# Deformable-convolution hat weights: the second fp16 part as a sum on GpSimd, with two buffers of negative hats

## The chip, the cores and the metric

One Trainium2 chip; the kernel runs on one core. The metric is the device time of one execution in microseconds. The time of the kernel before is the median of three runs.

## The reference

A two-layer "metaformer" on x of shape (16, 64, 16, 16). Layer 0 is a linear attention and a soft mixture of eight small networks; layer 1 is a deformable 3x3 convolution and a top-2 mixture of eight experts. Each is added to its input after a normalisation. What the change touches is the deformable convolution:

```python
out = conv2d(x, offset_w, offset_b)            # 27 channels of each pixel
o1, o2, mask_raw = split(out, 3, axis=1)       # y and x offsets of 9 taps, and their masks
mask = sigmoid(mask_raw)
py, px = base_y + off[:, 0], base_x + off[:, 1]
sampled = bilinear_sample(x, py, px) * mask    # 0 outside the image
result = einsum('ckhw,ock->ohw', sampled, w)
```

A bilinear sample at coordinate p gives row s the weight max(0, 1 - |p - s|): a "hat" over the 16 rows, and another over the 16 columns.

## The kernel before, in words

The 16 images are handled as 8 pairs p; 128 partitions hold two images of 64 channels. The program is written engine by engine, each with its own in-order list of instructions, tied by counting semaphores. The stages follow each other: attention, mixture 0, deformable convolution, mixture 1.

The deformable convolution has two stages. The first makes the hats of all eight pairs into one big fp16 tensor `HAT` (it is in `arena`); the second (from TensorE's `spread_x`, lines 753 to 775) reads `HAT`, and TensorE enters it only after the last hats are there (line 737). For one pair the first stage does this:

- GpSimd, `window` (342): copies the padded pair into one of two buffers `XW`.
- TensorE, `offsets` (631, 633): 20 matmuls that make the offsets; ScalarE, `offsets` (1005), copies them out of PSUM; TensorE, `to_pixel_rows` (646), turns them so that pixels lie on partitions.
- VectorE, `distances` (1376): dist = coordinate - s, for 2 x 36 coordinates and 16 places s, 1152 elements in each partition. ScalarE, `masks` (1012): the sigmoid of the mask.
- VectorE, `negative_hats` (1383, 1385, 1387): |dist| in place; |dist| - 1 for the y half (576 elements); (|dist| - 1) * mask for the x half. The result is `nhat`, one buffer, not clamped: where a hat is 0 it is positive.
- ScalarE, `first_part` (1016): the first fp16 part, relu(-nhat), into `HT`.
- VectorE, `second_part` (1393): the second fp16 part, min(nhat, 0) + first part, i.e. the rounding error of the first, negated, into `HT`. It waits for `first_part`.
- TensorE, `hats` (656): 18 transposes of `HT` into PSUM; ScalarE, `hats` (1023), copies them in three pieces into `HAT`.

The order on VectorE is written out by hand: `distances(p + 1)`, `second_part(p)`, `negative_hats(p + 1)`, and round again. On ScalarE, `ahead(p)` is `first_part(p)`, `masks(p + 1)`, `offsets(p + 2)`, `hats(p - 1)`. On TensorE, `ahead(p)` is `to_pixel_rows(p + 2)`, `offsets(p + 3)`, `hats(p)`. On GpSimd the windows follow one another, each as soon as TensorE has read the buffer; then come a memset of `GB` (362), which waits for the last offsets, and the copies of `leading_part` (349) for the second stage, of which two are needed early in it.

Of the kernel before, what the change touches and what calls it, by code (L numbers as in the profile page):

```python
# [18 lines left out]
ALU = mybir.AluOpType  # L19
ACT = mybir.ActivationFunctionType  # L20
# [6 lines left out]
P = 128  # L27
B, C, HH, WW = 16, 64, 16, 16
NPX = HH * WW
PAIRS = B // 2  # L30
QUADS = PAIRS // 2
QN = 2 * NPX
HALF = NPX // P
# [8 lines left out]
NCH = 4 * K2  # L42
# [67 lines left out]
def metaformer(nc, x_in, packs, sel16_in, out):  # L110
    ctx = ExitStack()
    with ctx:
        def sb(name, shape, dt=F32):
            return ctx.enter_context(nc.sbuf_tensor(name, shape, dt))

        def sem(name):
            return ctx.enter_context(nc.semaphore(name))
# [96 lines left out]
        wdp = sb("wdp", [P, 2, K2 * C], F32R)  # L214
        OFF = sb("OFF", [P, 2, NPX])
        dist = sb("dist", [P, HALF, NCH, 16])
        nhat = sb("nhat", [P, HALF, NCH, 16])
        mask = sb("mask", [P, HALF, NCH // 2])
        HT = sb("HT", [P, 2, HALF * GRP, 4, 2, 16], F16)

# [9 lines left out]
        def bank(b):  # L230
# [21 lines left out]
        v_f, v_fc, v_lg, a_lg, p_f, a_gr = (sem(n) for n in ("v_f", "v_fc", "v_lg", "a_lg", "p_f", "a_gr"))  # L252
        p_w1, a_h1, p_w2, v_h2, p_wo, v_xf = (sem(n) for n in ("p_w1", "a_h1", "p_w2", "v_h2", "p_wo", "v_xf"))

        p_off, a_off, p_offT, a_mask, v_hat, a_hi, v_lo, p_hT, a_hat, v_hc = (sem(n) for n in
            ("p_off", "a_off", "p_offT", "a_mask", "v_hat", "a_hi", "v_lo", "p_hT", "a_hat", "v_hc"))
        g_xw, g_xh, v_xl, p_ik, a_ik, p_rx, p_rep, a_hx, v_M, p_S, v_xd = (sem(n) for n in
            ("g_xw", "g_xh", "v_xl", "p_ik", "a_ik", "p_rx", "p_rep", "a_hx", "v_M", "p_S", "v_xd"))

# [10 lines left out]
        def pair(t, p):  # L270
            return t[:, bass.ds(p * NPX, NPX)]
# [4 lines left out]
        def none_yet(p):  # L276
            return isinstance(p, int) and p == 0

        def bc(ap, axis, n):

            ap = ap.unsqueeze(axis)
            shape = list(ap.shape)
            shape[axis] = n
            return ap.broadcast_to(shape)
# [13 lines left out]
        @block.sync  # L298
        def _(sp):
            sp.dma_start(W[0][:, :], packs[0]).then_inc(s_w[0], 16)  # L300
            for q in range(QUADS):
                sp.dma_start(X_p[:, 2 * q:2 * q + 2, :], x_v[:, 2 * q:2 * q + 2, :]).then_inc(s_x[q], 16)
            for n in range(1, len(PACKS)):
                sp.dma_start(W[n][:, :], packs[n]).then_inc(s_w[n], 16)
            sp.dma_start(s16[:, :], sel16_in).then_inc(s_sel, 16)

            for q in range(QUADS):
                sp.wait_ge(v_xm, q + 1)
                sp.dma_start(out_v[:, 2 * q:2 * q + 2, :], X_p[:, 2 * q:2 * q + 2, :]).then_inc(s_out, 16)
            sp.wait_ge(s_out, 16 * QUADS)  # L310


        @block.gpsimd
        def _(pool):
            nc.gpsimd.memset(XP[:, :, :, :], 0.0).then_inc(g_pad, 1)
            nc.gpsimd.memset(gT[:, :], 0.0).then_inc(g_pad, 1)


            def copy_pair(p, u):
                pool.wait_ge(v_xn, QUADS)  # L320
                if not (isinstance(p, int) and p < 2):
                    pool.wait_ge(p_qv, p * 2 - 2)
                nc.gpsimd.tensor_copy(XS[:, u, :], pair(XN, p)).then_inc(g_xs, 1)

            for u in range(2):
                copy_pair(u, u)
            with pool.Fori(1, PAIRS // 2) as b:
                p = b * 2
                for u in range(2):
                    copy_pair(p + u, u)  # L330


            pool.wait_ge(s_w[3], 16)
            nc.gpsimd.tensor_copy(wdp[:, 0, :], w("wd")).then_inc(g_wh, 1)
            pool.wait_ge(g_wh, 1)
            nc.gpsimd.tensor_tensor(wdp[:, 1, :], w("wd"), wdp[:, 0, :].bitcast(F32), ALU.subtract).then_inc(g_wp, 1)


            def window(p, u):
                if not (isinstance(p, int) and p < 2):  # L340
                    pool.wait_ge(p_off, p - 1)
                nc.gpsimd.tensor_copy(XW[:, u, :, :], XP[:, bass.ds(p, 1), :, :].squeeze(1)).then_inc(g_xw, 1)


            def leading_part(p, u):
                if not (isinstance(p, int) and p < 2):
                    pool.wait_ge(p_ik, (p - 1) * UNITS + 1)
                for i in range(2):
                    nc.gpsimd.tensor_copy(XC[:, u, i, :].rearrange("r (h w) -> r h w", h=HH), inner(slice(P), p))\
                        .then_inc(g_xh, 1)  # L350

            pool.wait_ge(v_xn, 2 * QUADS + 1)
            for u in range(2):
                window(u, u)
            for u in range(2):
                leading_part(u, u)
            with pool.Fori(1, PAIRS // 2) as b:
                pool.wait_ge(v_xn, b + 2 * QUADS + 1)
                for u in range(2):
                    window(b * 2 + u, u)  # L360
            pool.wait_ge(p_off, PAIRS)
            nc.gpsimd.memset(GB[:, :, :], 0.0).then_inc(g_pad, 1)
            with pool.Fori(1, PAIRS // 2) as b:
                for u in range(2):
                    leading_part(b * 2 + u, u)
# [3 lines left out]
        def _(pe):  # L369
# [120 lines left out]
            with pe.Fori(0, PAIRS // 2 - 1) as b:  # L490
                for u in range(2):
                    p = b * 2 + u
# [154 lines left out]
                last.then_inc(p_offT, 1)  # L647

            def hats(p, u):
                pe.wait_ge(v_lo, p + 1)  # L650
                if not none_yet(p):
                    pe.wait_ge(a_hat, 3 * p)
                for g in range(GRP):
                    for j in range(HALF):
                        o = bank(3 + g // 4).bitcast(F16)[:, (g % 4) * NPX + j * P:(g % 4) * NPX + (j + 1) * P]
                        last = nc.tensor.transpose(o, HT[:, u, j * GRP + g, :, :, :].rearrange("r c a s -> r (c a s)"),
                                                   ident16[:, :])
                    if g % 4 == 3 or g == GRP - 1:
                        last.then_inc(p_hT, 1)
# [18 lines left out]
            for m in range(QUADS * CH0):  # L678
                q, c = m // CH0, m % CH0
# [102 lines left out]
            for t in range(PAIRS * K2):  # L782
                p, u, k = t // K2, t // K2 % 2, t % K2
# [91 lines left out]
        def _(act):  # L875
            fn = nc.scalar.activation
# [65 lines left out]
            with act.Fori(0, PAIRS // 2 - 1) as b:  # L942
                for u in range(2):
                    p = b * 2 + u
# [60 lines left out]
                fn(OFF[:, u, :], bank(u)[:, 0:NPX], ACT.Copy).then_inc(a_off, 1)  # L1005

            def masks(p, u):
                act.wait_ge(v_hc, 2 * p + 1)
                if not none_yet(p):
                    act.wait_ge(v_hat, 2 * p)  # L1010
                rows = bank(ROW_BANKS[u])[:, 0:HALF * C].rearrange("r (j n) -> r j n", j=HALF)
                fn(mask[:, :, :], rows[:, :, NCH:NCH + NCH // 2], ACT.Sigmoid).then_inc(a_mask, 1)

            def first_part(p, u):
                act.wait_ge(v_hat, 2 * p + 2)
                fn(HT[:, u, :, :, 0, :], nhat[:, :, :, :].rearrange("r j (g c) s -> r (j g) c s", c=4), ACT.Relu,
                   scale=-1.0).then_inc(a_hi, 1)

            def hats(p):
# [113 lines left out]
        def _(dve):  # L1133
            tt, ts, stt, red = (nc.vector.tensor_tensor, nc.vector.tensor_scalar, nc.vector.scalar_tensor_tensor,
                                nc.vector.tensor_reduce)
# [112 lines left out]
            with dve.Fori(0, PAIRS // 2 - 1) as b:  # L1248
                for u in range(2):
                    p = b * 2 + u  # L1250
# [113 lines left out]
            residual0(QUADS - 1)  # L1364


            hc = Chain(dve, v_hc, 2)
            dve.wait_ge(s_w[3], 16)
            def distances(p, u):
                dve.wait_ge(p_offT, p + 1)  # L1370
# [5 lines left out]
                hc.link(tt(dist[:, :, :, :], bc(rows[:, :, 0:NCH], 3, 16), bc(bc(w("iota"), 1, NCH), 1, HALF),  # L1376
                           ALU.subtract))

            def negative_hats(p):

                if not none_yet(p):
                    dve.wait_ge(v_lo, p)
                hc.link(ts(dist[:, :, :, :].bitcast(I32), dist[:, :, :, :].bitcast(I32), 0x7fffffff, None,
                           ALU.bitwise_and))
                ts(nhat[:, :, 0:NCH // 2, :], dist[:, :, 0:NCH // 2, :], -1.0, None, ALU.add).then_inc(v_hat, 1)
                dve.wait_ge(a_mask, p + 1)
                stt(nhat[:, :, NCH // 2:NCH, :], dist[:, :, NCH // 2:NCH, :], -1.0, bc(mask[:, :, :], 3, 16), ALU.add,
                    ALU.mult).then_inc(v_hat, 1)

            def second_part(p, u):  # L1390
                dve.wait_ge(v_hat, 2 * p + 2)
                dve.wait_ge(a_hi, p + 1)
                stt(HT[:, u, :, :, 1, :], nhat[:, :, :, :].rearrange("r j (g c) s -> r (j g) c s", c=4), 0.0,  # L1393
                    HT[:, u, :, :, 0, :], ALU.min, ALU.add).then_inc(v_lo, 1)

            distances(0, 0)
            negative_hats(0)
            scaled(2, QUADS - 1, 0, 5, within_borders)
            with dve.Fori(0, PAIRS // 2 - 1) as b:
                for u in range(2):  # L1400
                    p = b * 2 + u
                    distances(p + 1, 1 - u)
                    second_part(p, u)
                    negative_hats(p + 1)
            distances(PAIRS - 1, 1)
            second_part(PAIRS - 2, 0)
            negative_hats(PAIRS - 1)
            second_part(PAIRS - 1, 1)

            def weights(p, u, k):  # L1410

# [207 lines left out]
```

## Time and profile before

| | us |
|---|---|
| median of 3 runs | 527.46 (525.0 to 529.62) |
| the profiled execution, its own time | 527.52 |
| its span, first to last instruction | 525.7 |
| hats of all pairs, from the first distances (191.37) to the second stage (241.55) | 50.2 |
| VectorE busy in the whole span | 294.4 |
| GpSimd busy in the whole span | 20.8 |

Times below are microseconds from the span's start. A row of the timeline is one instruction, or several of one line merged (x18), with its start, the time from its start to its end, engine, line, operation, what it writes and reads, and in brackets how long its engine was idle before it and what ended that. An engine's busy time is not the same as time on the path that sets the end.

### The profile page before, as it was taken

How to read it: one execution, taken by the hardware profiler on the slowest of the kernel's cores; microseconds unless marked ns; L12 is line 12 of the kernel's file. 1: busy time of each engine (PE TensorE's matmuls, PEld its weight loads, DVE VectorE, ACT ScalarE, POOL GpSimd, SP SyncE). 2: the span in 40 equal slices, each digit the busy share in tenths (PEclk: the TensorE clock that was granted, in tenths of full speed). 3: DMA queues.
4: the chain of work that ended last, by engine and by line, in shares of the span. 5: the costliest groups of instructions: out<-in, count | busy, mean ns of one | idle time of the engine just before them, and what ended most of it. 6: DMA issues, size and time to landing. Idle time of an engine off the chain costs nothing.

```text
span 525.7 us, 8284 instructions
## 1 busy us (share of the span) xinstructions
PE 467.9 (89%) x3026; PEld 217.2 (41%) x3026; DVE 294.4 (56%) x441; ACT 283.1 (54%) x526; POOL 20.8 (4%) x41
## 2 busy tenths in 40 slices
PE   8588887569999988857999999999997999999996
PEld 3355553126433345644444444444442333333331
DVE  3867762322655567983767677678454433333343
ACT  4545542423455444876444444444466677677764
POOL 2100100000001001020000000000000000000000
PEclk9699997558999998996999999999979999999999
DMA  8200000000000000000000000000000000000000
GB/s 306 89 2 0 0 0 0 1 0 0 1 1 2 1 0 1 1 1 1 0 1 2 1 1 1 1 1 2 0 1 0 0 21 2 0 20 1 20 1 21
DMA packets 3070, 6.67 MB, mean 13 GB/s; under 512 B 224, under 2 KB 2400, under 8 KB 2912
## 3 DMA queue, kind: packets, MB, share of 16 engines
q1 hardware_dynamic: 3040, 6.24, 3.2%
q8 instruction: 22, 0.36, 0.3%
q14 instruction: 8, 0.07, 0.0%
HBM read 5.20 MB, written 1.05 MB: 12 GB/s over the span
## 4 chain that ended last, share of the span: by engine, by line
PE 67%; DVE 18%; ACT 9%; issue 4%; DMA 1%; DVEq 1%; SPq 0%; ACTq 0%
PE PS L775 12%; PE PS L824 11%; PE PS L838 10%; PE PS L669 5%; PE PS L381 3%; DVE sq L1416 3%; PE PS L587 3%; PE PS L385 3%; PE PS L599 3%; PE PS L753 2%; PE PS L458 2%; PE PS L616 2%; DVE HT L1393 2%; DVE dist L1376 2%; PE PS L763 1%
## 5 line engine op out<-in xcount | busy, mean ns | idle before, releaser
L1416 DVE TENSOR_TENSOR sq<-PS,Z 128x1024 f32<-128x1024 f32 x72 | 88.1, 1225 | 39.8 <-PE PS L763 36.4
L1110 ACT ACTIVATE arena<-PS,W 128x512 f32<-128x512 f32 x128 | 77.5, 687 | 35.0 <-PE PS L824 34.9
L775 PE MATMUL PS<-sq,IK 128*64 128x256 f32 x576 | 78.8, 395 | 5.3 <-DVE sq L1416 2.7
L824 PE MATMUL PS<-XN,W 64*128 64x512 f32 x256 | 66.2, 636 | 1.1 <-ACT arena L1110 1.1
L1485 DVE SCALAR_TENSOR_TENSOR arena<-PS,W,arena 128x512 f32<-128x512 f32 x32 | 24.0, 751 | 73.7 <-PE PS L838 70.9
L838 PE MATMUL PS<-arena,W 128*64 128x512 f32 x256 | 62.2, 605 | 0.0
L1071 ACT ACTIVATE Z<-PS 128x512 f32<-128x512 f32 x72 | 42.9, 595 | 29.9 <-PE PS L753 15.0
L775 PEld LDWEIGHTS PS<-sq,IK 128*64 128x64 f32 x576 | 35.8, 137 | 32.6 <-DVE sq L1416 14.9
L1034 ACT ACTIVATE IK<-PS 128x512 f32<-128x512 f32 (+1 forms) x40 | 22.0, 554 | 43.7 <-PE PS L669 43.7
L824 PEld LDWEIGHTS PS<-XN,W 64*128 64x128 f32 x256 | 22.6, 192 | 42.7 <-ACT arena L1110 27.2
L1326 DVE SCALAR_TENSOR_TENSOR arena<-PS,nbi,arena 128x512 f32<-128x512 f32 x32 | 22.6, 747 | 21.7 <-PE PS L599 21.6
L988 ACT ACTIVATE arena<-PS,bi,sc 128x512 f32<-128x512 f32 x32 | 23.1, 772 | 18.8 <-PE PS L587 18.8
L381 PE MATMUL PS<-X,W 128*128 128x512 f32 x32 | 20.3, 724 | 14.2 <-DVE X L1278 13.1
L669 PE MATMUL PS<-wdp,XC 128*128 128x64 f32 (+1 forms) x128 | 32.0, 366 | 0.2 <-ACT IK L1034 0.2
L838 PEld LDWEIGHTS PS<-arena,W 128*64 128x64 f32 x256 | 15.4, 136 | 38.2 <-issue 29.2
L763 PE MATMUL PS<-arena,s 32*128 32x256 f16 x288 | 28.3, 275 | 0.0
L886 ACT ACTIVATE sq<-PS 128x512 f32<-128x512 f32 x16 | 9.5, 595 | 32.6 <-PE PS L381 32.6
L669 PEld LDWEIGHTS PS<-wdp,XC 128*128 128x128 f32 x128 | 17.6, 191 | 15.0 <-issue 14.2
L1488 DVE TENSOR_TENSOR X<-X,arena 128x512 f32 x32 | 22.1, 692 | 1.5
L1156 DVE TENSOR_TENSOR XN<-PS,sq 128x512 f32<-128x512 f32 x12 | 8.3, 690 | 24.5 <-ACT sq L894 24.5
L753 PE MATMUL PS<-arena,s 32*128 32x256 f16 x144 | 20.4, 279 | 1.6 <-ACT Z L1071 1.3
L1105 ACT ACTIVATE arena<-PS 128x512 f32<-128x512 f32 x32 | 19.6, 612 | 3.9 <-PE PS L829 3.9
(172 smaller groups left out, 621.3 us busy)
## 6 DMA issues: line engine op xcount, KB each, us to landing
W<-pack SPq DMA_DIRECT2D x1, 1568.0 KB, 11.9
X<-x SPq DMA_DIRECT2D x4, 256.0 KB, 5.3
out<-X SPq DMA_DIRECT2D x4, 256.0 KB, 2.2
W<-pack SPq DMA_DIRECT2D x1, 776.0 KB, 8.8
W<-pack SPq DMA_DIRECT2D x1, 742.0 KB, 7.4
W<-pack SPq DMA_DIRECT2D x1, 419.5 KB, 6.1
s<-sel SPq DMA_DIRECT2D x1, 352.0 KB, 12.0
W<-pack SPq DMA_DIRECT2D x1, 192.0 KB, 2.5
```

The costliest lines, as they stand in the source:

```text
L381: mm(bank(b), w("centre"), quad(X, q), start=True, stop=True).then_inc(p_cen, 1)
L669: last = mm(o, XC[:, u, i, h * P:(h + 1) * P], wdp[:, part, lo * C:hi * C], start=(part == 0), stop=(part == 1))
L753: last = mm(PS[:, i, s * NPX:(s + 1) * NPX], w("selx")[of_hat(ch), :], hat_rows(p, ch), start=True, stop=True)
L763: last = mm(PS[:, 2 + 2 * s + i, h * NPX:(h + 1) * NPX], w("sely", h, P)[of_hat(ch), :], hat_rows(p, ch), start=True, stop=True)
L775: last = mm(PS[i * C:(i + 1) * C, 7, u * NPX:(u + 1) * NPX], IK[:, u, i, h, k * C:(k + 1) * C], M[:, s, i, h, :], start=(k == 0 and h == 0 ...
L824: mm(bank(UP_BANKS[2 * c + i]), w("mw1")[own, at:at + P], quad(XN[own, :], q), start=True, stop=True)\
L838: last = mm(PS[i * C:(i + 1) * C, 3 + g % 2, :], w("mw2", 2 * (g % E1) + c, C), H[:, (4 * g + 2 * c + i) % 8, :], start=(c == 0), stop=(c ...
L988: fn(h1[:, (c % 2) * 2 + i, :], bank(i), ACT.Relu, scale=sc1[:, c:c + 1], bias=bi1[:, c:c + 1])\
L1071: fn(hx[:, s, :, :], PS[:, 0:2, s * NPX:(s + 1) * NPX], ACT.Copy).then_inc(a_hx, 1)
L1110: fn(H[:, n % 8, :], bank(UP_BANKS[2 * c + i]), ACT.Gelu, bias=w("mb1")[:, 2 * e + c:2 * e + c + 1])\
L1416: tt(M[:, s, :, :, :], PS[:, 2 + 2 * s:4 + 2 * s, :].rearrange("r i (h n) -> r i h n", h=HALF), bc(hx[:, s, :, :], 2, HALF), ALU.mult).the ...
L1485: stt(zw[:, g % 2, :], bank(3 + g % 2), w("mb2")[:, g:g + 1], wrep[:, g % 2, :], ALU.add, ALU.mult)\
```

## The change

`second_part` goes from VectorE to GpSimd, as a plain sum of the first part and `nhat`. For that `nhat` must be clamped to at most 0: the y half by a second operation in the same instruction (add, then min), the x half by a new VectorE instruction (min of |dist| and 1, in place) ahead of the multiplication by the mask. `nhat` has two buffers, so that `negative_hats(p)` waits for the sum of pair p - 2 instead of p - 1. On GpSimd the sum of pair p stands between `window(p + 2)` and `window(p + 3)`; the last two stand behind the memset and ahead of the remaining copies of `leading_part`.

```diff
-        nhat = sb("nhat", [P, HALF, NCH, 16])
+        nhat = sb("nhat", [P, 2, HALF, NCH, 16])
...
+            def second_part(p, u):
+                pool.wait_ge(v_hat, 2 * p + 2)
+                pool.wait_ge(a_hi, p + 1)
+                nc.gpsimd.tensor_tensor(HT[:, u, :, :, 1, :], HT[:, u, :, :, 0, :],
+                                        nhat[:, u, :, :, :].rearrange("r j (g c) s -> r (j g) c s", c=4), ALU.add)\
+                    .then_inc(g_lo, 1)
+
             with pool.Fori(1, PAIRS // 2) as b:
                 pool.wait_ge(v_xn, b + 2 * QUADS + 1)
                 for u in range(2):
                     window(b * 2 + u, u)
+                    second_part(b * 2 + u - 2, u)
             pool.wait_ge(p_off, PAIRS)
             nc.gpsimd.memset(GB[:, :, :], 0.0).then_inc(g_pad, 1)
+            for u in range(2):
+                second_part(PAIRS - 2 + u, u)
...
             def hats(p, u):
-                pe.wait_ge(v_lo, p + 1)
+                pe.wait_ge(g_lo, p + 1)
...
             def masks(p, u):
-                act.wait_ge(v_hc, 2 * p + 1)
+                act.wait_ge(v_hc, 3 * p + 1)
...
-            def negative_hats(p):
-
-                if not none_yet(p):
-                    dve.wait_ge(v_lo, p)
+            def negative_hats(p, u):
+                if not (isinstance(p, int) and p < 2):
+                    dve.wait_ge(g_lo, p - 1)
                 hc.link(ts(dist[:, :, :, :].bitcast(I32), dist[:, :, :, :].bitcast(I32), 0x7fffffff, None,
                            ALU.bitwise_and))
-                ts(nhat[:, :, 0:NCH // 2, :], dist[:, :, 0:NCH // 2, :], -1.0, None, ALU.add).then_inc(v_hat, 1)
+                ts(nhat[:, u, :, 0:NCH // 2, :], dist[:, :, 0:NCH // 2, :], -1.0, 0.0, ALU.add, ALU.min).then_inc(v_hat, 1)
+                some = dist[:, :, NCH // 2:NCH, :]
+                hc.link(ts(some, some, 1.0, None, ALU.min))
                 dve.wait_ge(a_mask, p + 1)
-                stt(nhat[:, :, NCH // 2:NCH, :], dist[:, :, NCH // 2:NCH, :], -1.0, bc(mask[:, :, :], 3, 16), ALU.add,
+                stt(nhat[:, u, :, NCH // 2:NCH, :], dist[:, :, NCH // 2:NCH, :], -1.0, bc(mask[:, :, :], 3, 16), ALU.add,
                     ALU.mult).then_inc(v_hat, 1)
 
-            def second_part(p, u):
-                dve.wait_ge(v_hat, 2 * p + 2)
-                dve.wait_ge(a_hi, p + 1)
-                stt(HT[:, u, :, :, 1, :], nhat[:, :, :, :].rearrange("r j (g c) s -> r (j g) c s", c=4), 0.0,
-                    HT[:, u, :, :, 0, :], ALU.min, ALU.add).then_inc(v_lo, 1)
...
                     distances(p + 1, 1 - u)
-                    second_part(p, u)
-                    negative_hats(p + 1)
+                    negative_hats(p + 1, 1 - u)
             distances(PAIRS - 1, 1)
-            second_part(PAIRS - 2, 0)
-            negative_hats(PAIRS - 1)
-            second_part(PAIRS - 1, 1)
+            negative_hats(PAIRS - 1, 1)
```

## Rows read from the trace of the kernel before

**Rows 1.** The page: busy time of each engine, share, instructions.
```profile
PE 467.9 (89%) x3026; PEld 217.2 (41%) x3026; DVE 294.4 (56%) x441; ACT 283.1 (54%) x526; POOL 20.8 (4%) x41
```

**Rows 2.** Busy time by stretch: span, engines (instructions), clock, DMA share, GB/s.
```profile
205.62:234.75 29.13, 22.33 (x236) 16.25 (x233) 27.90 (x31) 22.43 (x35) 5.65 (x6) 0.97 0.00 1
...
234.75:241.55 6.80, 4.85 (x34) 4.32 (x33) 1.36 (x1) 5.48 (x7) 0.00 (x0) 0.53 0.00 0
```

**Rows 3.** Chain of waits, 205.62 to 234.70, shares by line.
```profile
by line: DVE dist L1376 28.3%; DVE HT L1393 28.3%; DVE nhat L1387 18.0%; DVE dist L1383 16.6%; issue 7.2%; DVE nhat L1385 2.5%; DVEq L1399 1.0%; DVEq L1374 0.4%; DVEq L1391 0.3%; DVEq L1392 0.1%
```

**Rows 4.** Timeline of VectorE, pairs 1, 3, 4 and 7.
```profile
204.87 0.75 DVE L1387 SCALAR_TENSOR_TENSOR nhat<-dist,mask 128x576 f32<-128x576 f32 x1
...
215.44 1.36 DVE L1376 TENSOR_TENSOR dist<-PS,W 128x1152 f32<-128x1152 f32 x1
...
218.22 0.76 DVE L1383 TENSOR_SCALAR dist<-dist 128x1152 int32<-128x1152 int32 x1
...
219.01 0.46 DVE L1385 TENSOR_SCALAR nhat<-dist 128x576 f32<-128x576 f32 x1
...
219.39 0.75 DVE L1387 SCALAR_TENSOR_TENSOR nhat<-dist,mask 128x576 f32<-128x576 f32 x1
...
234.00 0.75 DVE L1387 SCALAR_TENSOR_TENSOR nhat<-dist,mask 128x576 f32<-128x576 f32 x1
```

**Rows 5.** Timeline of ScalarE, from the first pair to the fifth.
```profile
201.03 1.17 ACT L1016 ACTIVATE HT<-nhat 128x1152 f16<-128x1152 f32 x1
...
202.35 0.21 ACT L1012 ACTIVATE mask<-PS 128x36 f32<-128x36 f32 x1
...
208.30 2.21 ACT L1023 ACTIVATE arena<-PS 128x1024 f16 x3 [0.25 <-PE PS L656]
...
220.18 1.16 ACT L1016 ACTIVATE HT<-nhat 128x1152 f16<-128x1152 f32 x1 [0.76 <-DVE nhat L1387]
```

**Rows 6.** Timeline of TensorE in the hats' stage.
```profile
203.55 3.84 PE L633 MATMUL PS<-Z,W 128*64 128x256 f32 x17
...
207.55 1.18 PE L656 MATMUL PS<-ident,HT 128*128 128x128 f16 x18
...
213.12 2.16 PE L633 MATMUL PS<-Z,W 128*64 128x256 f32 x17
...
238.19 2.08 PE L656 MATMUL PS<-ident,HT 128*128 128x128 f16 x18 [1.63 <-ACT arena L1023]
...
241.55 0.28 PE L753 MATMUL PS<-arena,s 32*128 32x256 f16 x2 [0.32 <-issue]
```

**Rows 7.** GpSimd's instructions by line and shape: busy us, mean ns, idle before.
```profile
L336 POOL TENSOR_TENSOR wdp<-W,wdp 128x576 fp32r<-128x576 f32 x1 | 1.4, 1398 | 0.1
...
L334 POOL CAST wdp<-W 128x576 fp32r<-128x576 f32 x1 | 0.7, 667 | 0.0
...
L342 POOL COPY Z<-XP 128x324 f32<-128x324 f32 x2 | 0.8, 455 | 98.3 <-DVE XP L1156 98.3
...
L349 POOL CAST XC<-XP 128x256 fp32r<-128x256 f32 x4 | 1.4, 402 | 0.0
```

**Rows 8.** Timeline of GpSimd and VectorE where both touch SBUF.
```profile
207.81 0.91 POOL L342 COPY Z<-XP 128x324 f32 x1 [7.81 <-PE PS L631]
...
215.69 0.46 POOL L342 COPY Z<-XP 128x324 f32 x1 [3.57 <-PE PS L631]
...
225.14 1.80 POOL L362 MEMSET Z<- 128x2048 f16 x1 [9.00 <-PE PS L631]
...
226.89 1.20 POOL L349 CAST XC<-XP 128x256 fp32r x1
...
207.05 1.36 DVE L1393 SCALAR_TENSOR_TENSOR HT<-nhat,HT 128x1152 f16<-128x1152 f32 x1
...
208.44 0.90 DVE L1383 TENSOR_SCALAR dist<-dist 128x1152 int32<-128x1152 int32 x1
...
226.47 1.36 DVE L1393 SCALAR_TENSOR_TENSOR HT<-nhat,HT 128x1152 f16<-128x1152 f32 x1
```

More of the change, by code:

```diff
@@ L253, in metaformer @@
         p_w1, a_h1, p_w2, v_h2, p_wo, v_xf = (sem(n) for n in ("p_w1", "a_h1", "p_w2", "v_h2", "p_wo", "v_xf"))
-        p_off, a_off, p_offT, a_mask, v_hat, a_hi, v_lo, p_hT, a_hat, v_hc = (sem(n) for n in
-            ("p_off", "a_off", "p_offT", "a_mask", "v_hat", "a_hi", "v_lo", "p_hT", "a_hat", "v_hc"))
+        p_off, a_off, p_offT, a_mask, v_hat, a_hi, g_lo, p_hT, a_hat, v_hc = (sem(n) for n in
+            ("p_off", "a_off", "p_offT", "a_mask", "v_hat", "a_hi", "g_lo", "p_hT", "a_hat", "v_hc"))
         g_xw, g_xh, v_xl, p_ik, a_ik, p_rx, p_rep, a_hx, v_M, p_S, v_xd = (sem(n) for n in
@@ L1015, in first_part @@
                 act.wait_ge(v_hat, 2 * p + 2)
-                fn(HT[:, u, :, :, 0, :], nhat[:, :, :, :].rearrange("r j (g c) s -> r (j g) c s", c=4), ACT.Relu,
+                fn(HT[:, u, :, :, 0, :], nhat[:, u, :, :, :].rearrange("r j (g c) s -> r (j g) c s", c=4), ACT.Relu,
                    scale=-1.0).then_inc(a_hi, 1)
@@ L1364, in _ @@
             residual0(QUADS - 1)
-            hc = Chain(dve, v_hc, 2)
+            hc = Chain(dve, v_hc, 3)
             dve.wait_ge(s_w[3], 16)
@@ L1377, in distances @@
                            ALU.subtract))
-            def negative_hats(p):
-                if not none_yet(p):
-                    dve.wait_ge(v_lo, p)
+            def negative_hats(p, u):
+                if not (isinstance(p, int) and p < 2):
+                    dve.wait_ge(g_lo, p - 1)
                 hc.link(ts(dist[:, :, :, :].bitcast(I32), dist[:, :, :, :].bitcast(I32), 0x7fffffff, None,
                            ALU.bitwise_and))
-                ts(nhat[:, :, 0:NCH // 2, :], dist[:, :, 0:NCH // 2, :], -1.0, None, ALU.add).then_inc(v_hat, 1)
+                ts(nhat[:, u, :, 0:NCH // 2, :], dist[:, :, 0:NCH // 2, :], -1.0, 0.0, ALU.add, ALU.min).then_inc(v_hat, 1)
+                some = dist[:, :, NCH // 2:NCH, :]
+                hc.link(ts(some, some, 1.0, None, ALU.min))
                 dve.wait_ge(a_mask, p + 1)
-                stt(nhat[:, :, NCH // 2:NCH, :], dist[:, :, NCH // 2:NCH, :], -1.0, bc(mask[:, :, :], 3, 16), ALU.add,
+                stt(nhat[:, u, :, NCH // 2:NCH, :], dist[:, :, NCH // 2:NCH, :], -1.0, bc(mask[:, :, :], 3, 16), ALU.add,
                     ALU.mult).then_inc(v_hat, 1)
-            def second_part(p, u):
-                dve.wait_ge(v_hat, 2 * p + 2)
-                dve.wait_ge(a_hi, p + 1)
-                stt(HT[:, u, :, :, 1, :], nhat[:, :, :, :].rearrange("r j (g c) s -> r (j g) c s", c=4), 0.0,
-                    HT[:, u, :, :, 0, :], ALU.min, ALU.add).then_inc(v_lo, 1)
             distances(0, 0)
-            negative_hats(0)
+            negative_hats(0, 0)
             scaled(2, QUADS - 1, 0, 5, within_borders)
```

## The prediction

> **What bounds the kernel now.** The page says only that no engine is full and that GpSimd is nearly empty: 20.8 of 525.7 us [rows 1]. That looks like free room for an instruction taken from VectorE, so the question is what limits the stage in which the change lies. I read the busy time by stretch next. From the end of pair 1's negative hats (204.87 + 0.75 = 205.62 [rows 4]) to that of pair 7's (234.00 + 0.75 = 234.75) VectorE is busy 27.90 of 29.13 us; ScalarE and TensorE have a quarter free [rows 2]. The chain of waits says the same: between these times it holds only VectorE's own instructions and issue time, L1393 (the one that moves) with 28.3% [rows 3]. So the stage is bound by VectorE, 29.13 / 6 = 4.86 us a pair. It ends when TensorE enters the second stage at 241.55 [rows 6], 6.80 us after pair 7's negative hats. No later work can start earlier, so what this stage gains or loses, the kernel gains or loses.
>
> **The change, part by part.** All times below count from the end of one pair's negative hats, the last VectorE instruction for it.
>
> VectorE loses L1393, 1.36 us [rows 8] and 0.03 of issue, and gains the min on 576 elements. That has no row; the nearest is the add of the same size in the same engine, 0.46 us [rows 4], and I take this with 0.03 for its wait (bounds: 0.38 if nothing is waited for, 0.75 as the two-input one of that size). The second operation in the y half's instruction I cost at nothing: L1383 and L1385 cost time by elements, 0.76 for 1152 and 0.46 for 576. Alone, VectorE would then need 1.39 (distances) + 0.79 (absolute) + 0.38 (y half; the next one starts 0.38 behind it [rows 4]) + 0.49 (min) + 0.78 (x half) = 3.83 us a pair, 1.0 less than now. This is the gain that the edit seems to offer.
>
> GpSimd gains a sum of two inputs of 1152 elements. The one row of that kind is L336: 1.40 us for 576. One-input rows give GpSimd's fixed part: 0.455 us for 324 and 0.667 for 576 [rows 7] is 0.84 ns an element and 0.18 fixed. So 2.1 ns an element on two inputs, and 0.18 + 2.42 = 2.60 us; doubling L336 gives 2.80. I take 2.65. The fp16 operands have no row; bounds are one input's rate, 0.18 + 0.97 = 1.15, and three streams in turn, 0.18 + 2.90 = 3.1.
>
> Now the point that decides. GpSimd and VectorE hold each other up [rows 8]. The window copy at 207.81 takes 0.91 us, not 0.455: it starts while L1393, with two inputs in SBUF, runs until 208.41, and ends 0.31 after that. The absolute behind it, issued at 208.44, takes 0.90, not 0.76: it ends at 209.34, 0.62 after the copy's end at 208.72. The cast at 226.89 takes 1.20, not 0.40 [rows 7, 8], and ends 0.26 after the next L1393. Each time the later one ends its own duration less 0.14 us after the earlier. The copy at 215.69 ran its usual 0.46 beside the distances of 215.44 [rows 4, 8], whose one input is in PSUM. So distances and GpSimd go together; absolute and L1393 do not go with it. The y half and the new min are of the absolute's kind, the x half (dist and mask, both in SBUF) of L1393's; I count all four as excluded. And a waiting GpSimd got in at the next instruction boundary, not after a row of them.
>
> What these rows cannot show is whether a GpSimd instruction of 2.65 us holds VectorE throughout, as one of 0.4 does. The Trainium skill, "SBUF — State Buffer", section "Who interferes with whom", says that whoever issues first gets the shared pair of ports for the whole instruction and the other blocks fully, and that this meets VectorE instructions with two SBUF inputs and those in a 2-port mode. By that rule the change costs what is worked out next, 538; without it the first rival's 527 would be the likelier.
>
> One pair then goes so. First part on ScalarE: starts 0.04 after the x half (220.18 against 219.39 + 0.75 [rows 4, 5]) and takes 1.16: 1.20. Meanwhile VectorE does the next distances to 1.39. GpSimd answers within some 0.1: the sum runs 1.30 to 3.95, and the absolute, due at 1.42, stands. Then in turn: absolute 0.76 - 0.14 to 4.57; the window queued behind the sum, 0.46 - 0.14, to 4.89; y half 0.46 - 0.14 to 5.21; min 0.38 to 5.59; x half 0.78 to 6.37. If the absolute goes first, the order changes and the sum hardly. The second buffer of negative hats gives nothing back: the sum is ready as soon as ScalarE is, so its block falls in front of the same pair of instructions every time. So 6.37 us a pair against 4.86.
>
> Start: pair 1's x half now waits for pair 0's sum. First part of pair 0 ends at 202.20, the mask at 202.56 [rows 5]; sum 202.30 to 204.95, x half ends at 205.56, as now (205.62). Four intervals (pairs 1 to 5) with a window: 4 x 6.37 = 25.48. Pair 5 to 6 has the memset in the window's place, 1.80. It ran beside L1393 without stretching it (1.36) [rows 8], but no absolute or add of before met it: bounds 0 and 1.80 - 0.14 = 1.66. I take 1.66, as these would have to write beside it: 6.37 - 0.32 + 1.66 = 7.71. Pair 6 to 7 has nothing behind the sum: about 6.20. Together 39.39 against 29.13: +10.26. End: 1.20 + 0.10 + 2.65 + 0.05 to pair 7's transposes, and from there as now, 238.19 to 241.55 [rows 6], 3.36: 7.36 against 6.80, +0.56.
>
> What else moves: on GpSimd each window now stands behind a sum, and with it offsets, transposes and copies on TensorE and ScalarE. Per pair TensorE needs about 2.4 (2.16 for 17 of its 20 offsets matmuls [rows 6]) + 1.18 = 3.6 us and a few short matmuls for the pixel rows, hidden in 6.37. But it idles longer: at 203.55 the same 17 took 3.84, and in the end stretch, with a granted clock of 0.53, the transposes took 2.08 [rows 2, 6]. At that rate throughout it needs 4.3 + 2.1 and the short ones, about 7, and would then bind instead: some 0.7 x 5, +3.5. The remaining `leading_part` copies come later by the whole delay, but so does their reader.
>
> Sum: +10.8 us on the profiled 527.52, which lies 0.06 from the median of three: **538.3**. Of its unknowns, GpSimd's 2.60 to 3.1 gives -0.4 to +3.2 (seven sums), the memset -1.66, the min -0.7 to +1.7, TensorE's clock up to +3.5. The low ends together give 535; the high ends together 547, of which I take 545.
>
> **Rivals.** (1) The hold is short: VectorE runs on while GpSimd sums. Then the order on GpSimd binds: sum 2.65, window 0.46, offsets 2.4, transposes to the first copy 0.75 (207.55 to 208.30), copies 2.21 [rows 5, 6], first part 1.16, and some 0.4 of answers are 10.0 us, in which two pairs pass, since ScalarE's copies of pair p - 1 stand ahead of the first part of p + 1. That is 5.0 a pair; the first two intervals, where the loop still has slack, go at VectorE's rate, about 4. 2 x 4 + 4 x 5.0 = 28.0 against 29.13, and +0.56 at the end: the gain of 1.0 on VectorE is lost to this queue, and the time is 527.0, not slower. It decides as soon as a sum holds VectorE for less than 2.65 - (6.37 - 4.86) = 1.15 us. For it: no row shows a long hold. Against: both rows with a collision show a full one. If the sum were cheap as well (1.15), the loop would be 4.25 a pair and the end 0.94 shorter, 523; VectorE's 3.83 alone gives 520.5.
> (2) GpSimd waits until VectorE's four are through, and sums beside the next distances: 3.83 + (2.65 - 0.14 - 1.36) = 5.0, with the window 5.3 a pair: 4 x 5.3 + 2 x 5.0 = 31.2, +2.1, the memset up to +1.7 and the end +0.56: about 531. Against it, the copy and the cast, which got in at the first boundary [rows 8].
> (3) The hold is full but the sum cheap, 1.15: 6.37 - 1.50 = 4.87 a pair: 19.5 + 6.2 + 4.7 = 30.4, +1.3, and the end -0.94: 528.
>
> **How the numbers follow.** The forecast has 0.73; rival 1 0.13, of which 0.05 below 522; rival 2 0.08; rival 3 0.06. A change of 1%, 5.3 us, is about what can be told from none. Over 1% slower: the forecast alone, 0.73; within 1%: 0.08 + 0.08 + 0.06 = 0.22; faster 0.05. The range runs from 530, to take in rival 2, up to 545.
>
> **What would show it.** Right: absolutes of 3 us and more, each ending with GpSimd's sum; sums near 2.65 when they go first; 6.4 us from x half to x half; VectorE with long instructions and no more work. Wrong: absolutes of 0.76 beside a running sum (rival 1, with first parts waiting for copies); sums of 4 us ending after an x half (rival 2); sums near 1.2 (rival 3); offsets matmuls at the slow rate on the chain (the upper end).

## The result, and the profile after

The changed kernel takes 537.71 us (median of four, 536.69 to 539.0) against 527.92 us (also four, one more than ahead of the prediction): ratio 1.0193, 95% interval 1.014 to 1.0245. It is slower, by 9.8 us; the forecast was 538.3.

The page first. GpSimd's busy time doubles [rows 1], and VectorE's grows, although an instruction of 1.36 us a pair was exchanged for one of 0.45:

```profile
PE 470.7 (88%) x3026; PEld 219.3 (41%) x3026; DVE 304.2 (57%) x441; ACT 283.0 (53%) x526; POOL 40.2 (8%) x49
```

Busy time by stretch (span, then the engines, granted clock, DMA share, GB/s), from pair 1's negative hats to pair 7's, and from there to the second stage:

```profile
206.44:245.38 38.94, 25.88 (x251) 19.09 (x252) 37.40 (x30) 22.53 (x35) 19.88 (x12) 0.89 0.00 1
...
245.38:252.55 7.17, 4.06 (x28) 3.50 (x28) 0.00 (x1) 5.48 (x7) 3.07 (x3) 0.50 0.00 0
```

The matching stretches of before took 29.13 and 6.80 us [rows 2]. VectorE is "busy" 37.40 of 38.94 us; the next views tell with what. The chain of waits over the first stretch:

```profile
by line: DVE dist L1392 34.4%; DVE dist L1386 14.1%; PE PS L643 11.6%; DVE dist L1396 11.6%; DVE nhat L1398 10.2%; issue 8.3%; ACT arena L1033 3.3%; PE PS L666 3.1%; POOL Z L342 2.6%; ACT HT L1026 0.6%; ACT mask L1022 0.6%; DVE nhat L1394 0
```

Where L1393 stood with 28.3% [rows 3], the absolute (now L1392) has 34.4%, twice its 16.6%. The timeline of VectorE shows why. Its rows here are one instruction each of pairs 1 and 3, the whole of pair 5, and the absolute of pair 6:

```profile
203.77 2.67 DVE L1398 SCALAR_TENSOR_TENSOR nhat<-dist,mask 128x576 f32<-128x576 f32 x1 [2.27 <-ACT mask L1022]
...
215.81 2.65 DVE L1396 TENSOR_SCALAR dist<-dist 128x576 f32<-128x576 f32 x1
...
225.54 1.36 DVE L1386 TENSOR_TENSOR dist<-PS,W 128x1152 f32<-128x1152 f32 x1
...
226.94 2.92 DVE L1392 TENSOR_SCALAR dist<-dist 128x1152 int32<-128x1152 int32 x1
...
229.89 0.59 DVE L1394 TENSOR_SCALAR nhat<-dist 128x576 f32<-128x576 f32 x1
...
230.40 0.45 DVE L1396 TENSOR_SCALAR dist<-dist 128x576 f32<-128x576 f32 x1
...
230.88 0.76 DVE L1398 SCALAR_TENSOR_TENSOR nhat<-dist,mask 128x576 f32<-128x576 f32 x1
...
233.07 4.66 DVE L1392 TENSOR_SCALAR dist<-dist 128x1152 int32<-128x1152 int32 x1
```

and that of GpSimd beside it:

```profile
203.44 2.38 POOL L360 TENSOR_TENSOR HT<-HT,nhat 128x1152 f16<-128x1152 f16 x1 [12.70 <-ACT HT L1026]
...
215.65 2.50 POOL L360 TENSOR_TENSOR HT<-HT,nhat 128x1152 f16<-128x1152 f16 x1 [4.55 <-ACT HT L1026]
...
226.86 2.38 POOL L360 TENSOR_TENSOR HT<-HT,nhat 128x1152 f16<-128x1152 f16 x1 [2.82 <-ACT HT L1026]
...
229.18 0.98 POOL L342 COPY Z<-XP 128x324 f32 x1
...
232.98 2.39 POOL L360 TENSOR_TENSOR HT<-HT,nhat 128x1152 f16<-128x1152 f16 x1 [2.82 <-ACT HT L1026]
...
235.31 1.80 POOL L370 MEMSET Z<- 128x2048 f16 x1
...
246.72 2.38 POOL L360 TENSOR_TENSOR HT<-HT,nhat 128x1152 f16<-128x1152 f16 x1 [3.61 <-ACT HT L1026]
```

The absolute of 0.76 us [rows 4] takes 2.92: issued at 226.94, it ends at 229.86, 0.62 after the sum's end at 229.24. The window behind the sum ends 0.30 after the absolute, the y half 0.32 after the window. The x half of pair 1 (203.77) and the new min of pair 3 (215.81), whichever happened to stand next, are stretched in the same way, to 2.67 and 2.65; each ends its own duration less 0.14 us after the sum. A stretched instruction counts as busy, and so VectorE's busy time hides the wait.

From the end of pair 0's x half (196.80 before, 197.98 after) to the second stage's first row (241.55 and 252.55) it was 44.75 and is 54.57 us: +9.8 of the span's +10.5. The rest, +1.2 ahead of the stage and -0.5 behind it, lies in stretches that the change does not touch.

### The profile page after: what moved, and what is told of

It reads as the page before. It is cut to its first block, busy times and chain, and to the rows that moved or that the text cites. A ratio compares the mean times of both kernels' runs of the same rounds, so it can differ in the third digit from the quotient of the medians.

```text
span 536.2 us, 8316 instructions
## 1 busy us (share of the span) xinstructions
PE 470.7 (88%) x3026; PEld 219.3 (41%) x3026; DVE 304.2 (57%) x441; ACT 283.0 (53%) x526; POOL 40.2 (8%) x49
## 4 chain that ended last, share of the span: by engine, by line
PE 69%; DVE 16%; ACT 8%; issue 4%; POOL 1%; DVEq 0%; ACTq 0%; POOLq 0%
PE PS L785 12%; PE PS L834 11%; PE PS L848 10%; PE PS L679 5%; PE PS L391 4%; DVE sq L1418 3%; PE PS L597 3%; PE PS L395 3%; PE PS L609 3%; DVE dist L1392 2%; PE PS L763 2%; PE PS L468 2%; PE PS L626 2%; PE PS L773 1%; PE PS L643 1%
## 5 line engine op out<-in xcount | busy, mean ns | idle before, releaser
L1081 ACT ACTIVATE Z<-PS 128x512 f32<-128x512 f32 x72 | 42.9, 595 | 29.9 <-PE PS L763 15.1
L391 PE MATMUL PS<-X,W 128*128 128x512 f32 x32 | 21.5, 770 | 14.2 <-DVE X L1288 13.4
L848 PEld LDWEIGHTS PS<-arena,W 128*64 128x64 f32 x256 | 15.4, 136 | 38.4 <-issue 29.4
L773 PE MATMUL PS<-arena,s 32*128 32x256 f16 x288 | 28.3, 275 | 0.0
L643 PE MATMUL PS<-Z,W 128*64 128x256 f32 x144 | 21.1, 416 | 7.4 <-POOL Z L342 7.4
```

The lines of the kernel that those rows point to most:

```text
L391: mm(bank(b), w("centre"), quad(X, q), start=True, stop=True).then_inc(p_cen, 1)
L643: return mm(o, w("woff", t, C), src, start=start, stop=stop)
L773: last = mm(PS[:, 2 + 2 * s + i, h * NPX:(h + 1) * NPX], w("sely", h, P)[of_hat(ch), :], hat_rows(p, ch), start=True, stop=True)
L848: last = mm(PS[i * C:(i + 1) * C, 3 + g % 2, :], w("mw2", 2 * (g % E1) + c, C), H[:, (4 * g + 2 * c + i) % 8, :], start=(c == 0), stop=(c ...
L1081: fn(hx[:, s, :, :], PS[:, 0:2, s * NPX:(s + 1) * NPX], ACT.Copy).then_inc(a_hx, 1)
```

## The experiments

Two theories stood against each other. The first: a sum on GpSimd excludes, for its whole length, any of the four VectorE instructions that follow the distances. The rival: the order on GpSimd's own queue binds, where the sum now stands ahead of the windows.

**Dose: less and more of the sum.** Three kernels change how much GpSimd sums.

```diff
+                hv = HT[:, u, :, :, :, :].rearrange("r (j g) c a s -> r j (g c) a s", j=HALF)
-                nc.gpsimd.tensor_tensor(HT[:, u, :, :, 1, :], HT[:, u, :, :, 0, :], nhat[:, u, ...], ALU.add)
+                nc.gpsimd.tensor_tensor(hv[:, :, 0:n, 1, :], hv[:, :, 0:n, 0, :], nhat[:, u, :, 0:n, :], ALU.add)
```

with n = 2 (tiny) and n = 18 (half) of 36; these two leave the rest of the second part out, as zeros written once ahead of the stage. The double one has a second sum into a spare buffer ahead of the real one.

> GpSimd sums only 2 of the 36 coordinates of each image half (64 of 1152 elements); the second part of the others is left out (set to 0 once). Theory (a sum holds VectorE for its whole length): the sum shrinks from 2.38 to some 0.35 us, each of eight stands on the path, so 537.7 less about 8 x 2.0 = 16, floored by TensorE's 4.1 us a pair: 521 to 524, absolutes back at 0.76 to 1.0 us. Rival (no hold; the queue on GpSimd binds, in which a sum counts once in two pairs): 6 x 1.0 + 2 x 2.0 less: 527 to 528, absolutes short either way.

> GpSimd sums only the y half (576 of 1152 elements); the second part of the x half is left out (set to 0 once). Theory: the sum takes about 1.28 us and each us less of it is a us less for a pair: 8 x 1.1 = 8.8 less than 537.7, 529; 5.0 us from x half to x half. Rival (the queue): 6 x 0.55 + 2 x 1.1 = 5.5 less, 532; 5.6 us a pair.

> GpSimd makes each sum twice, first into a spare buffer that nobody reads. Theory: both sums exclude VectorE's two-port and two-input instructions, so a pair takes 2.2 to 2.4 us more, wherever the absolute gets in: 8 x 2.3 = 18 more than 537.7, 554 to 557, 8.4 us a pair. Rival (the queue): 6 x 1.2 + 2 x 2.4 = 12 more, 550, 7.3 us a pair.

| kernel | sum, us | steady us from x half to x half | time, us | ratio to before (95%) |
|---|---|---|---|---|
| tiny | 0.31 | 4.1 to 4.3 | 524.72 | 0.9945 (0.9909 to 0.998) |
| half | 1.28 | 5.03 | 531.49 | 1.0102 (1.0049 to 1.0156) |
| the changed kernel | 2.38 | 6.13 | 537.71 | 1.0193 (1.014 to 1.0245) |
| double | 2.38 + 2.90 | 8.32 | 552.82 | 1.0481 (1.0437 to 1.0525) |

The times alone do not decide: all three lie between what the theory and the rival expected, and half lies nearer to the rival. The steady pairs do decide: 5.03 us for half and 8.32 for double, where the theory expected 5.0 and 8.4 and the rival 5.6 and 7.3. From tiny (4.2) through half to whole, the pair grows by 0.8 and 1.10 us where the sum grows by 0.97 and 1.10: close to one for one, and not one for two. GpSimd and VectorE in the kernel with the half sum, same columns as above:

```profile
216.59 1.29 POOL L364 TENSOR_TENSOR HT<-HT,nhat 128x576 f16<-128x576 f16 x1 [1.95 <-ACT HT L1030]
```

```profile
216.68 1.82 DVE L1396 TENSOR_SCALAR dist<-dist 128x1152 int32<-128x1152 int32 x1
```

The sum ends at 217.88 and the absolute at 218.50, again 0.62 later. In the kernel with the double sum:

```profile
223.78 2.38 POOL L361 TENSOR_TENSOR spare<-HT,nhat 128x1152 f16<-128x1152 f16 x1 [2.45 <-ACT HT L1029]
...
226.12 2.90 POOL L363 TENSOR_TENSOR HT<-HT,nhat 128x1152 f16<-128x1152 f16 x1
```

```profile
223.86 2.91 DVE L1395 TENSOR_SCALAR dist<-dist 128x1152 int32<-128x1152 int32 x1
```

The absolute got in between the two sums (ends at 226.77; the first sum ended at 226.16), and the second sum was held until then, 2.90 against 2.38. The totals missed for these reasons. In double, pair 1's x half came in between the sums, so seven sums count and not eight, 7 x 2.2 = 15.4 against 552.8 - 537.7 = 15.1. In half, the stage is 8.0 us shorter in the profiled execution (46.56 against 54.57), but the medians differ by only 6.2, inside what the intervals leave. In tiny, VectorE waits once, for 1.61 us, for TensorE's pixel rows, and the pair with the memset takes 5.56, since there the y half is held until the memset's end (2.18 us instead of 0.46); both are left with the shortest sum.

**The sum back on VectorE.** Is it the hold, or the new form (the extra min, the waits, the two buffers)?

```diff
+            def second_part(p, u):
+                dve.wait_ge(v_hat, 2 * p + 2)
+                dve.wait_ge(a_hi, p + 1)
+                tt(HT[:, u, :, :, 1, :], HT[:, u, :, :, 0, :], nhat[:, u, ...], ALU.add).then_inc(g_lo, 1)
...
                     distances(p + 1, 1 - u)
+                    second_part(p, u)
                     negative_hats(p + 1, 1 - u)
```

> The clamped negative hats, the extra min and the two buffers stay; only the sum goes back to VectorE, as a plain sum in its old place. Theory (the loss is GpSimd's hold, not the new form): VectorE binds again with 3.83 + 1.39 = 5.2 us a pair, so 6 x 0.36 = 2 us over the kernel before: 530. Rival (the loss lies in the extra min, the longer chain of waits and the two buffers): 535 or more, near the changed kernel.

530.49 us, ratio 1.0068 (1.0035 to 1.0102), with steady pairs of 5.28 us. So the new form costs some 3 us of its own (VectorE has the min besides); the place of the sum costs the other 7.

**The windows one sum earlier.** GpSimd's order is `window(2)`, `window(3)`, and then `second_part(p)`, `window(p + 4)`.

> As the changed kernel, but every window stands one sum earlier on GpSimd, so that TensorE's offsets wait for no sum of their own pair. Theory (the ports' hold binds): the window still meets the absolute behind the sum, so a pair stays at 6.1 us; only the 0.7 us in which VectorE waited once for TensorE goes: 537. Rival (the queue on GpSimd binds): offsets, transposes and copies come 2 to 3 us earlier for each pair, and at least 0.5 us a pair goes: 534 or less.

537.23 us, ratio 1.0165 (1.011 to 1.0219): no measurable gain, as theory said. In the changed kernel the offsets of each pair from 3 to 7 start only after the sum of three pairs before; now four of these five start before that sum ends, and the transposes of pair 2 come at 218.40 and not at 221.13. A pair still takes 6.0 to 6.1 us (7.74 with the memset), with the absolute held as before. GpSimd and VectorE in one pair:

```profile
214.66 2.39 POOL L360 TENSOR_TENSOR HT<-HT,nhat 128x1152 f16<-128x1152 f16 x1 [2.75 <-ACT HT L1031]
```

```profile
214.81 2.85 DVE L1397 TENSOR_SCALAR dist<-dist 128x1152 int32<-128x1152 int32 x1
```

What went is the changed kernel's one wait for pixel rows (0.68 us, from pair 2 to 3). So the queue's order was not what bound the steady pairs.

**The sum beside the distances.** If the distances, with one input in SBUF, leave GpSimd alone, a sum that starts with them hides 1.36 us.

```diff
-                pool.wait_ge(v_hat, 2 * p + 2)
+                pool.wait_ge(v_hat, 2 * PAIRS if isinstance(p, int) else 2 * p + 4)
```

> As the changed kernel, but the sum of pair p also waits for the negative hats of pair p + 1 (the last two for pair 7's), so that it starts with the distances of p + 2, whose one SBUF input leaves GpSimd alone. Theory: 1.2 us of each sum is hidden there; 0.15 + 2.38, window or absolute 0.3 to 0.6, and the rest 1.8 are 5.2 to 5.4 us a pair, pair 1 comes 1.9 earlier, the end 1.2 later: 530 to 533. Rival (any VectorE work is held up by a sum): later sums and nothing hidden, 538 to 540.

534.48 us, ratio 1.0107 (1.0052 to 1.0161): 3 us better than the changed kernel, but outside the 530 to 533. A row of VectorE tells what came instead:

```profile
214.53 1.36 DVE L1386 TENSOR_TENSOR dist<-PS,W 128x1152 f32<-128x1152 f32 x1 [3.85 <-PE PS L656]
```

It waited 3.85 us for TensorE's pixel rows, and three more times 1.33 to 3.47: the windows now stood behind later sums. Here the rival's queue does bind. Hence the same with the windows one sum earlier:

> The kernel whose sums start beside the distances, with every window one sum earlier. Theory: there the pairs took 5.14 us where VectorE waited for nothing else and 5.7 to 7.7 where it waited for TensorE's pixel rows, behind offsets that waited for a late window; with the windows earlier all pairs take 5.1 to 5.2, 4 to 5 us less than its 534.5: 530. Rival (the late sums themselves hold the transposes and these the pixel rows): 533 to 535.

532.09 us, ratio 1.0075 (1.0049 to 1.0102). The four intervals from pair 1 to 5 take 5.22 us each, as expected; of the waits for pixel rows two short ones are left (0.34 and 0.67), both inside a sum's time. Half of the expected gain did not come: the interval with the memset takes 6.48, and the end 8.9 us, as the last two sums both wait for pair 7 and run one behind the other. One pair of it:

```profile
220.08 2.39 POOL L360 TENSOR_TENSOR HT<-HT,nhat 128x1152 f16<-128x1152 f16 x1 [2.43 <-DVE nhat L1403]
```

```profile
219.96 1.36 DVE L1391 TENSOR_TENSOR dist<-PS,W 128x1152 f32<-128x1152 f32 x1
...
222.58 0.90 DVE L1397 TENSOR_SCALAR dist<-dist 128x1152 int32<-128x1152 int32 x1 [1.27 <-POOL HT L360]
```

The distances take their 1.36 beside a sum that takes its 2.39: neither is stretched. The absolute now waits for the sum's semaphore, which shows as 1.27 us of idle time and not as a longer instruction.

**Half the sum, where it fits.** A sum of 1.28 us fits beside distances of 1.36. ScalarE makes the first part in two instructions, y half first, so that GpSimd's sum of the y half can start as soon as the x half of the negative hats is done; VectorE makes the x half's second part, clamped as before, without the extra min.

```diff
-                act.wait_ge(v_hat, 2 * p + 2)
...
+                for n in range(2):
+                    act.wait_ge(v_hat, 2 * p + n + 1)
+                    some = slice(n * (NCH // 2), (n + 1) * (NCH // 2))
+                    fn(hv[:, :, some, 0, :], nhat[:, u, :, some, :], ACT.Relu, scale=-1.0).then_inc(a_hi, 1)
...
+                for j in range(HALF):
+                    stt(hv[:, j, NCH // 2:NCH, 1, :], nhat[:, u, j, NCH // 2:NCH, :], 0.0, hv[:, j, NCH // 2:NCH, 0, :],
+                        ALU.min, ALU.add).then_inc(v_lo, 1)
```

> GpSimd sums only the y half, and its first part is made ahead of the x half (ScalarE in two instructions), so that the sum of 1.28 us starts with the next distances and ends with them; VectorE makes the x half's second part as before (two instructions of 288 elements, which clamp), without the extra min. Theory: GpSimd costs VectorE little beyond a window's 0.3; 1.39 + 0.82 + 0.79 + 0.38 + 0.78 and 0.3 are 4.4 to 4.5 us a pair against 4.86 of the kernel before: 6 x 0.4 = 2 to 3 us less than before's 527.5, 524 to 526. Rival (GpSimd's work costs VectorE its length wherever it stands): 4.2 + 1.3 + 0.3 = 5.8 a pair, 533 or more.

526.89 us, ratio 0.9972 (0.9945 to 1.0000): 11 us under the changed kernel, but not clearly under the one before, and just outside the expected 524 to 526. Its steady pairs take 4.35 to 4.5 us, as expected; the interval from pair 2 to 3 took 6.45 us and the one with the memset 4.97. With the windows one sum earlier and the memset behind the last sums:

> The kernel with the y half on GpSimd, its windows one sum earlier and the memset behind the last sums. Theory: a sum that fits beside the distances costs nothing, and the two stretches in which that kernel lost time (6.45 us from pair 2 to 3, waiting for TensorE and then for ScalarE; 4.97 at the memset) come down to its steady 4.4: 2 to 2.5 us less than its 526.9, 524 to 525, 0.5% under the kernel before. Rival (the windows were not what TensorE waited for there; its slow rate was): only the memset's 0.6, 526.

524.40 us, ratio 0.9936 (0.9905 to 0.9967): faster than the kernel before. It is 2.5 us under the kernel above as well, but there the intervals overlap. One pair of it:

```profile
220.77 1.36 DVE L1394 TENSOR_TENSOR dist<-PS,W 128x1152 f32<-128x1152 f32 x1
...
222.32 0.83 DVE L1412 SCALAR_TENSOR_TENSOR HT<-nhat,HT 128x288 f16<-128x288 f32 x2 [0.20 <-DVE dist L1394]
...
223.07 0.75 DVE L1400 TENSOR_SCALAR dist<-dist 128x1152 int32<-128x1152 int32 x1
```

```profile
221.09 1.28 POOL L361 TENSOR_TENSOR HT<-HT,nhat 128x576 f16<-128x576 f16 x1 [2.87 <-ACT HT L1035]
```

The sum ends at 222.37, the x half's second part starts at 222.32, and the absolute takes 0.75. In the other steady pairs the x half's second part takes up to 1.10 us, so the sum does not always fit. From pair 2 to 3 it is 5.1 us instead of 6.45: VectorE no longer waits for pixel rows there, only 0.26 us for ScalarE's first part, but the second part then meets the sum and takes 1.63.

## Why the prediction came out right, and where its steps missed

- **Stage bound by VectorE, gain and loss passed on whole**: right, 9.8 of the span's 10.5 us lie in the stage. The forecast had 10.8 there; that the profiled execution grew by 10.7 us is luck, as 0.7 of it came from stretches that the change does not touch.
- **The hold**: right. Each of the seven sums from pair 0 to pair 6 held one VectorE instruction until its end; the distances were never stretched. All four kinds were met: the absolute, the x half and the min in the changed kernel, the y half in the double one (2.52 us instead of 0.46). What rested on a rule, that a long instruction holds as a short one does, the runs now show for sums of 1.28 and of 2.38 us and for two in a row. The Trainium skill, "SBUF — State Buffer", section "Who interferes with whom", says that whoever issues first gets the shared pair for the whole instruction. The trace agrees for the sums, but not for the memset: it went ahead of an absolute that had been issued 2.2 us earlier (235.31 and 233.07), and there the measurement decides.
- **A pair at 6.37**: 6.13. The term that was mis-sized is the sum, 2.38 us and not 2.65; its estimate was drawn from one row with fp32 inputs. The other waits and the order behind the sum (absolute, window, y half) came as worked out, to 0.1 us.
- **Start, no change**: -0.36, from the end of pair 0's x half, most of it the sum's 0.27. **Intervals, +10.26**: 38.94 - 29.13 = +9.81. Three pairs took 0.24 less each, the last 0.20 less, the memset's 0.03 more; pair 2 to 3, with 6.81, took 0.44 more: -0.45. There the distances waited 0.68 us for TensorE's pixel rows. The offsets ahead of these had waited 2.09 us for a window behind the first sum, and then ran at a granted clock of 0.50, the level of 1.2 GHz: 17 matmuls took 4.10 us, and 2.16 from the next pair on, at 1.00. The prediction had the slow rate as an upper end over five pairs and not in the sum; it cost time once. It needed the late window too: with the windows one sum earlier the same 17 took 3.84 us, and the wait was gone. TensorE's timeline (with the start of the second stage) and VectorE's:

```profile
206.81 4.10 PE L643 MATMUL PS<-Z,W 128*64 128x256 f32 x17 [2.09 <-POOL Z L342]
...
252.55 0.34 PE L763 MATMUL PS<-arena,s 32*128 32x256 f16 x2 [0.32 <-issue]
```

```profile
213.25 1.36 DVE L1386 TENSOR_TENSOR dist<-PS,W 128x1152 f32<-128x1152 f32 x1 [0.68 <-PE PS L656]
```

- **Memset, 7.71 for that pair**: 7.74, by another way, and so by luck. The absolute did not get in between: it stood 4.66 us, through the sum and the memset, and ended 0.62 after the memset. With a sum of 2.38 the prediction's order would have given 7.44; the order that came costs 0.30 more.
- **End, +0.56**: 7.17 - 6.80 = +0.37, again less by a shorter sum.
- **The total**: a sum sized 0.27 too long, eight times, is 2.2 us too much; the wait and the memset's order, which the forecast did not have, gave 1.0 back. That the stage came within 1.0 of the forecast is in part this cancelling.
- **Rivals**: (1) falls: no VectorE instruction of the four ran beside a sum, and moving the windows gave nothing. But its queue is real; it binds as soon as the sums come later. (2) falls: sums went first at the first boundary. (3) falls with 2.38 us; but what it assumes, that a pair costs less one for one with a shorter sum, held from 2.38 down to 1.28.

## What to carry to other kernels

An idle engine is not free room if its instructions hold up those of the engine that binds. Ask of each instruction that is to go there which ones of the busy engine cannot run beside it, and for these count both lengths, one behind the other. Busy time does not show such a wait; an instruction of one shape whose duration varies does. If work must go to the neighbour, cut it to what fits beside instructions that do not collide, and look at what stands behind it in its queue.

## What the runs showed of the hardware

- A memset on GpSimd, which reads nothing, did not hold up VectorE's instructions with two inputs in SBUF, but did hold the absolute. In the kernel of 526.89 us (the y half's sum on GpSimd, windows in their old place), one memset (226.82 to 228.63) left the x half's second part at 0.83 us for its two instructions and stretched the absolute to 1.64:

```profile
226.82 1.81 POOL L370 MEMSET Z<- 128x2048 f16 x1
```

```profile
226.86 0.83 DVE L1407 SCALAR_TENSOR_TENSOR HT<-nhat,HT 128x288 f16<-128x288 f32 x2
...
227.61 1.64 DVE L1395 TENSOR_SCALAR dist<-dist 128x1152 int32<-128x1152 int32 x1
```

- Behind a sum, a waiting absolute went ahead of a copy or of another sum (2.92, 2.91 us), but a memset went ahead of the absolute (4.66 in the changed kernel and with the windows one sum earlier, 3.56 behind the half sum).
- GpSimd's sum of an fp16 and an fp32 input with fp16 out took 0.31, 1.28 and 2.38 us for 64, 576 and 1152 elements, 1.9 ns an element; the one with two fp32 inputs took 1.40 for 576 [rows 7].
